# Metaformer layer on eight cores: the bias network's pre-activations as f16 matmuls, the first normalisation in halves, small vectors through a transpose, new engine orders

### What is the reference?

```python
def _relative_bias(h, w, w1, b1, w2, b2):            # hidden 192, 8 heads
    rel = (coords[:, None, :] - coords[None, :, :]) / (31, 31)
    hidden = gelu(rel @ w1 + b1)                     # exact gelu
    return transpose(hidden @ w2 + b2, (2, 0, 1))
def conv(x):                                          # (8, 384, 32, 32), n = 1024 tokens
    q, k, v = split_heads(tokens @ qkv_w + qkv_b)    # 8 heads of 48
    attn = softmax(q * scale @ k^T + _relative_bias)
    return (attn @ v) @ proj_w + proj_b
x = x + conv(layernorm over channels(x))
t = to_tokens(x)
# bitlinear: weights to +-1 by groups, output scaled by its group's largest value and clipped
t = t + bitlinear(gelu(bitlinear(layernorm(t), W1, b1)), W2, b2)
```

### What was edited?

- The hidden layer's pre-activations come from TensorE: f16 weights in a high and a low row (97 rows with the bias row, gain 32) against the f16 integer steps; six tiles of 128 x 1024 replace eight chunks of 96 x 1024, and ScalarE takes the gelu out of PSUM.
- x is loaded in halves of the tokens, and the first normalisation, and the first three projections' first halves, run half by half. The variances add the three channel blocks in PSUM instead of on VectorE.
- The qkv weights are loaded by channel block, V's part last. GpSimd makes the high part of the q and k weights and VectorE the rest in one operation (before: ScalarE, VectorE and GpSimd in three).
- Small vectors (b1, proj_b, b2, the q and k bias, the flag) are loaded as rows and turned by one transpose.
- All four bias transfers of pair 0 are issued by one queue; pair 1's follow the turned vectors.
- All engines' orders are new; two of the last weight loads change places.

```diff
 PE_ORDER = order("""
-    qkh0.0 qkh1.0 qkh0.1 qk0.0 qk1.0 qk0.1 m0.0 m0.1 m0.2 m0.3 v0 m0.4 m0.5 m0.6 m0.7 v1 ct0 m1.0 m1.1 v2 s0.0 s0.1
-    s0.2 s0.3 m1.2 qkh1.1 m1.3 qk1.1 v3 m1.4 s0.4 ...
+    pre0 pre1 pre2 mean0.0 pre3 var0.0 pre4 mean0.1 rstd0.0 ta0 pre5 ta1 tb0 ta2 ta3 qka0.0 tb1 qkb0.0 qka1.0 turn
+    var0.1 qkb1.0 qka0.1 qkb0.1 rstd0.1 qkc0.0 qkc1.0 qkc0.1 qk0.0 qk1.0 qk0.1 v0 v1 qkh1.1 qk1.1 m0.0 v2 m0.1 m0.2
+    m0.3 v3 m0.4 m0.5 m0.6 m0.7 m1.0 qkh0.2 ct0 qk0.2 qkh1.2 qk1.2 m1.1 s0.0 m1.2 s0.1 s0.2 ...
...
             for k in range(KC):
-                sp.dma_start(t[:, k, :], x_v[:, k, :]).then_inc(x_in[k], 16)
+            for f in range(2): for k in range(KC):
+                    sp.dma_start(t[:, k, half(f)], x_v[:, k, half(f)]).then_inc(x_in[f][k], 16)
+            sp.dma_start(wtmp[:, 0, 0:2 * C], wqkv[:, 0, 0:2 * C]).then_inc(wqkv_in[0], 16)
...
+            for n, vector in zip(VECTORS, (b1, proj_b, b2)):
+                sp.dma_start(vectors[at:at + n, :], vector.rearrange("(k p) -> k p", p=P)).then_inc(S["vec_in"], 16)
...
-            load_bias(sp, 0, range(RT // 2))
+            load_bias(sp, 0, range(RT))
+            read(sp, ("turn",))
             load_bias(sp, 1, range(RT))
-            sp.dma_start(b1s[:, :], b1.rearrange("(k p) -> p k", p=P)).then_inc(S["late_in"], 16)
...
 tensor
+        def hidden_inputs(q):
...
+            for e in range(2):
+                for k in range(2):
+                    for i, to in enumerate(parts):
...
+                        last = nc.tensor.matmul(buf[to, half(e)], w1p[:, k, P:MLP] if b else w1p[:, k, 0:P],
+                                                step.to_broadcast([TERMS, TDY, PITCH]), start=k == 0, stop=k == 1)
...
+            if ln == 0:
+                for k in range(KC):
+                    pe.wait_ge(S["sq_ready"], f * KC + k + 1)
+                    for i in range(HT2):
...
+                        last = nc.tensor.matmul(buf[:, i:i + 1], sq[0][:, k, at:at + P], mean_w[:, 0:1],
+                                                start=k == i == 0, stop=(k, i) == (KC - 1, HT2 - 1))
...
-        for c in range(TCH):
-            table_chunk(c)
-        for f in range(2):
-            means(0, f)
...
 scalar
-        for c in range(TCH):
-            act.wait_ge(pre_ready[c % 2], c // 2 + 1)
-            nc.scalar.activation(hid[c], pre[c].rearrange("p a y x -> p a (y x)"), ACT.Gelu).then_inc(S["hid_ready"], 1)
...
+        for q in range(3):
+            hidden_out(q)
+        for k in range(KC):
+            square(0, 0, k)
+        hidden_out(3)
+        deviation(0, 0)
+        hidden_out(4)
+        for k in range(KC):
+            high_part(0, 0, k)
+        hidden_out(5)
+        for k in range(KC):
+            square(0, 1, k)
+        table_of(ACT.Sqrt)
+        deviation(0, 1)
...
 vector
-        for c in (0, 2, 4, 6):
-            pre_chunk(dve, nc.vector, c)
-        for f in range(2):
-            channel_sum(0, f)
...
-        lift(slice(0, 2 * C), KC)
...
+        channel_sum(0, 0)
+        for k in range(KC):
+            centred(0, 0, k)
+        channel_sum(0, 1)
+        inverse(0, 0)
+        weights_rest(0)
+        for k in range(KC):
+            normalise(0, 0, k)
+        for k in range(KC):
+            centred(0, 1, k)
+        for s in range(1, KC):
+            weights_rest(s)
+        dve.wait_ge(S["b2_in"], 16 * RT)
+        table_out(0)
+        for k in range(1, KC):
+            rest(0, 0, k)
+        table_out(1)
```

More of the change, by code:

```diff
@@ L54 @@
 TDY = HALF // PITCH
+GAIN = 32.0
+STEP = GAIN / (HT - 1)
+TERMS = 3 * 32 + 1
+HIDDEN = ((0, 0), (0, 1), (1, 0), (0, 2), (0, 3), (1, 1))
+VECTORS = (FK, KC, KC)
+ROWS = sum(VECTORS) + 2 * PAIRS
 RING = 3
@@ new lines @@
+POOL_ORDER = order("""
+    s0.1 s0.4 s1.1 s1.4 s2.1 s2.4 s3.1 parts0 s3.4 fold0.0 fold0.1 fold0.2 pads s4.1 parts1 s4.4 s5.1 parts2 s5.4
+    fold1.0 fold1.1 fold1.2 s6.1 s6.4 parts3 parts4 s7.1 split parts5 s7.4 parts6 rest1.0.0 parts7 rest1.1.0""")
+PLACES_FIRST = {("pre", 0): 0, ("pre", 1): 1, ("pre", 2): 2, ("mean", 0, 0): 0, ("pre", 3): 1, ("pre", 4): 2,
+                ("mean", 0, 1): 0, ("rstd", 0, 0): 1, ("pre", 5): 2, ("qka", 0, 0): 1, ("qka", 1, 0): 0, ("turn",): 2,
+                ("qka", 0, 1): 2}
@@ L150, in bank_of @@
     return at if n < len(PIECES) - 1 else slice(at.start - HALF, at.stop - HALF)
-WITH_TILE = ("qkh", "v", "m", "ct", "s", "rb", "gsum", "lot", "pa", "pb", "mean", "var", "rstd", "ot", "fa", "fb", "gam")
+WITH_TILE = ("pre", "turn", "qka", "qkh", "v", "m", "ct", "s", "rb", "gsum", "lot", "pa", "pb", "mean", "var", "rstd", "ot", "fa", "fb", "gam")
 def ring_places():
     places, uses, count = {}, [0] * (RING + 2), [0, 0]
-    for step in FIRST + PE_ORDER + LATE:
-        if step[0] not in WITH_TILE:
+    for step in PE_ORDER + LATE:
+        if step[0] not in WITH_TILE or step == ("var", 0, 0):
             continue
-        small = step in (("ot", LAST), ("rb", LAST)) or step[0] in ("mean", "var", "rstd") and step[1:] == (1, 1)
-        slot = RING + count[1] % 2 if small else count[0] % RING
-        places[("qk", *step[1:]) if step[0] == "qkh" else step] = (slot, uses[slot])
+        small = step in (("ot", LAST), ("rb", LAST), ("var", 0, 1), ("rstd", 0, 1)) or \
+            step[0] in ("mean", "var", "rstd") and step[1:] == (1, 1)
+        slot = PLACES_FIRST.get(step, RING + count[1] % 2 if small else ROTATION[count[0] % RING])
+        places[("qk", *step[1:]) if step[0] in ("qka", "qkh") else step] = (slot, uses[slot])
         uses[slot] += 1
-        count[small] += 1
+        count[small] += step not in PLACES_FIRST
     return places
@@ L213, in program @@
     rc, sums = (sbuf(n, [P, 2, HT2]) for n in ("rc", "sums"))
[L214 to L217, removed]
+    qkb, qkb_cs = (sbuf(n, [P, 2 * PAIRS]) for n in ("qkb", "qkb_cs"))
+    cols_in = sbuf("cols_in", [P, ROWS + 1])
+    b1s, pb, b2s = (cols_in[:, at:at + n] for at, n in ((0, FK), (FK, KC), (FK + KC, KC)))
+    flag = cols_in[:, ROWS:ROWS + 1]
+    hi, lo, used = (sbuf(n, [P, 1]) for n in ("hi", "lo", "used"))
     am = sbuf("am", [P, 2, 2 * FK + 1])
@@ L249, in program @@
     CH = 2 * HALF
[L250 to L253, removed]
+    hid = [made[:, q * CH:(q + 1) * CH] for q in range(len(HIDDEN))]
     tab_s = zp_flat[:, 4 * N:4 * N + 2 * HALF].rearrange("p (r n) -> p r n", r=2)
[L255 to L262, removed]
+    small = made[:, len(HIDDEN) * CH:]
+    w1r = small[0:1, 0:2 * MLP].rearrange("p (k n) -> p k n", k=2)
+    b1r = small[64:65, 0:MLP]
+    small = small[:, 2 * MLP:]
+    w1p = small[0:TERMS, 0:MLP].bitcast(F16).rearrange("p (k n) -> p k n", k=2)
+    small = small[:, MLP:]
+    steps = small[0:TERMS, 0:HT].bitcast(F16)
+    small = small[:, HT:]
+    b2c = small[:, 2:3]
+    w2p = small[:, 4:4 + 2 * 32].rearrange("p (a n) -> p a n", a=2)
+    small = small[:, 4 + 2 * 32:]
+    vectors = small[0:ROWS, 0:P]
+    live_row = small[0:1, P:P + 1]
     wp = qk_flat[:, 2 * N:2 * N + PAIRS * C].rearrange("p (k n) -> p k n", n=C)
@@ L301, in program @@
     S = {n: sem("s_" + n) for n in names}
-    x_in = [sem(f"x_in{k}") for k in range(KC)]
-    pre_ready = [sem(f"pre_ready{i}") for i in range(2)]
+    x_in = [[sem(f"x_in{f}{k}") for k in range(KC)] for f in range(2)]
+    wqkv_in = [sem(f"wqkv_in{k}") for k in range(KC)]
     raw_in = [sem(f"raw_in{i}") for i in range(2)]
@@ L312, in taken @@
         eng.wait_ge(free[slot], c + 1)
-        if slot >= RING and c == 0:
-            eng.wait_ge(S["osb_ready"], UNITS - 1 + slot - RING)
+        if slot >= RING:
+            if c == 0:
+                eng.wait_ge(S["tab_ready"], slot - RING + 1)
+            elif c == 1:
+                eng.wait_ge(S["osb_ready"], UNITS - 1 + slot - RING)
         return tiles[slot], ready[slot]
@@ new lines, in _ @@
+            wqkv = qkv_w.rearrange("(k p) n -> p k n", p=P)
+            sp.dma_start(wtmp[:, 0, 0:2 * C], wqkv[:, 0, 0:2 * C]).then_inc(wqkv_in[0], 16)
+            sp.wait_ge(S["pads"], 2)
+            sp.dma_start(w2p[:, 0, 0:HEADS], mlp_w2[0:P]).then_inc(S["mlp2_in"], 16)
+            for hh in range(2):
+                sp.dma_start(w2p[seat(hh), 1, 0:HEADS], mlp_w2[P:MLP]).then_inc(S["mlp2_in"], 16)
+            for k in range(1, KC):
+                sp.dma_start(wtmp[:, k, 0:2 * C], wqkv[:, k, 0:2 * C]).then_inc(wqkv_in[k], 16)
@@ new lines, in _ @@
+            sp.wait_ge(S["qkb_pads"], 1)
+            at = 0
+            for n, vector in zip(VECTORS, (b1, proj_b, b2)):
+                sp.dma_start(vectors[at:at + n, :], vector.rearrange("(k p) -> k p", p=P)).then_inc(S["vec_in"], 16)
+                at += n
+            sp.dma_start(vectors[at:at + 2 * PAIRS, :].rearrange("c (h d) -> c h d", d=SEAT)[:, :, 0:D],
+                         qkv_b[0:2 * C].rearrange("(c h d) -> c h d", h=2, d=D)).then_inc(S["vec_in"], 16)
+            sp.dma_start(live_row, live_in).then_inc(S["vec_in"], 16)
@@ L503, in _ @@
```

(232 more changed lines are left out.)

153 lines of the change are left out of this document (56 added, 97 removed).

### Where does the old version spend its time?

One profiled execution on the slowest core, in us unless ns is written; L12 is line 12 of the kernel. 1 busy time (PEld: TensorE's weight loads), 2 busy tenths in 40 slices (PEclk: granted clock), 3 DMA queues, 4 the chain that ended last, 5 costly groups with the idle time before them and its releaser, 6 DMA issues.

```text
span 357.7 us, 4579 instructions; the slowest of 8 cores (352.6 to 357.7 us)
## 1 busy us (share of the span) xinstructions
PE 308.8 (86%) x1720; PEld 126.2 (35%) x1720; DVE 274.7 (77%) x405; ACT 195.4 (55%) x254; POOL 105.0 (29%) x96
## 2 busy tenths in 40 slices
PE   0758878999999997999799998789999999999960
PEld 0326323442332331232122332134355554544450
DVE  6997686679788777988979789654828776589957
ACT  3755420063555473667768777886552565597030
POOL 6806520022022022188702888165002010000001
PEclk9986986899999999999799999999989999999995
DMA  5929999001002796808943700000000000000004
GB/s 161 235 59 230 235 201 167 2 0 44 3 0 45 154 203 128 266 1 155 199 84 110 223 2 1 2 0 2 0 0 2 0 2 0 1 3 0 0 2 176
DMA packets 12902, 27.69 MB, mean 77 GB/s; under 512 B 7056, under 2 KB 9488, under 8 KB 11856
## 3 DMA queue, kind: packets, MB, share of 16 engines
q1 hardware_dynamic: 10432, 25.14, 30.1%
q10 hardware_dynamic: 2448, 2.26, 2.9%
HBM read 24.47 MB, written 1.70 MB: 73 GB/s over the span
## 4 chain that ended last, share of the span: by engine, by line
PE 57%; DVE 14%; ACT 9%; DMA 7%; issue 5%; POOL 4%; ACTq 2%; SPq 1%; DVEq 0%; POOLq 0%
PE acc L721 10%; PE ring L816 9%; PE ring L788 9%; PE ring L704 7%; PE ring L649 6%; DMA bias<-tab 6%; PE ring L768 5%; PE ring L669 5%; POOL xn L559 3%; ACT xn L943 3%; PE ring L687 3%; ACT zp L905 2%; DVE qk L385 2%; DVE ring L1092 2%; DVE prod L1132 1%
## 5 line engine op out<-in xcount | busy, mean ns | idle before, releaser
L1092 DVE CUSTOM_DVE_ANT_1 ring<-ring,bias 128x1024 f32<-128x1024 f32 x64 | 77.6, 1239 | 9.1 <-PE ring L687 6.5
L905 ACT ACTIVATE zp<-zp 128x1024 f32<-128x1024 f32 x64 | 66.1, 1050 | 22.6 <-issue 10.3
L721 PE MATMUL acc<-zp,v 128*64 128x512 f32 x256 | 69.9, 629 | 3.6 <-ACT zp L905 3.6
L583 POOL TENSOR_TENSOR zp<-zp,bias 128x1024 f32<-128x1024 f32 x16 | 37.8, 2364 | 107.9 <-ACT zp L898 107.9
L1099 DVE TENSOR_TENSOR zp<-ring,bias 128x1024 f32<-128x1024 f32 x48 | 57.9, 1220 | 10.1 <-PE ring L704 9.1
L704 PE MATMUL ring<-qk 64*128 64x512 f16 x384 | 50.8, 382 | 1.0 <-DVE qk L1069 0.4
L649 PE MATMUL ring<-xn,room 128*128 128x512 f16 x144 | 33.5, 380 | 1.5 <-DVE xn L376 1.1
L687 PE MATMUL ring<-qk 64*128 64x512 f16 x96 | 26.9, 400 | 8.1 <-DVE cm L1092 3.4
L788 PE MATMUL ring<-xn,room 128*128 128x512 f16 x144 | 31.7, 379 | 0.0
L704 PEld LDWEIGHTS ring<-qk 64*128 64x128 f16 x384 | 15.9, 95 | 37.5 <-issue 13.4
L898 ACT ACTIVATE zp<-ring 128x1024 f32<-128x1024 f32 x16 | 16.4, 1023 | 17.3 <-PE ring L704 15.7
(11 more groups left out here) (151 smaller groups left out, 457.9 us busy)
## 6 DMA issues: line engine op xcount, KB each, us to landing
bias<-tab SPq DMA_DIRECT2D x14, 952.0 KB, 17.7
room<-L_ffn_W SPq DMA_DIRECT2D x2, 2304.0 KB, 10.4
bias<-tab ACTq DMA_DIRECT2D x2, 952.0 KB, 14.6
room<-L_conv_qkv_w SPq DMA_DIRECT2D x1, 1728.0 KB, 10.3
t<-x SPq DMA_DIRECT2D x3, 512.0 KB, 6.4
out<-t SPq DMA_DIRECT2D x5, 256.0 KB, 2.2
qk<-L_conv_proj_w SPq DMA_DIRECT2D x2, 288.0 KB, 4.4
xo<-qk SPq DMA_DIRECT2D x4, 128.0 KB, 2.3
```

The lines of the kernel that those rows point to most:

```text
L583: nc.gpsimd.tensor_tensor(scores, scores, score_bias(u, j), ALU.add).then_inc(S["pool_added"], 1)
L721: last = nc.tensor.matmul(acc[SEAT * hh:SEAT * (hh + 1), f, :], v[:, j, 2 * p + hh, :], zp[:, (u * NT + j) % Z, hh, :], start=first, stop= ...
L905: nc.scalar.activation(probs(u, j), probs(u, j), ACT.Exp, scale=SCALE).then_inc(S["p_ready"], 1)
L1092: nc.vector.tensor_tensor_reduce(out=image(buf[:, :]), in0=image(buf[:, :]), in1=max_bias(u, hh, i), scale=1.0, scalar=-3.0e38, op0=ALU.ad ...
```

### How long did it take before?

| | before |
|---|---|
| median of 3 runs (lowest, highest) | 359.97 us (359.16, 360.27) |
| the profiled execution's own time | 359.84 us |
| its span on the slowest core | 357.7 us (cores: 352.6 to 357.7) |
| PE / PE weight load busy | 308.8 / 126.2 us |
| DVE / ACT / POOL busy | 274.7 / 195.4 / 105.0 us |
| DMA moved | 27.69 MB in 12902 packets |

### What was predicted before the run?

TensorE was taken to bound the middle (busy 34.91 of 35 us, 83 to 118 us). Moved work 9.8 us, earlier scores 2 and thinner stretch 1 gave 13 us; a quarter lost later, net 10: about 350 us, 341 to 358.

### What happened to the run time?

Run time went up by 2.0%.

The change made the kernel slower: 366.32 us (364.06 to 366.78, median of 4 runs) against 360.12 us for the kernel before. The ratio is 1.0205, with a 95% interval of 1.0157 to 1.0252. It is taken from the four executions in which the two dies ran alike (366.25, 366.39, 367.58 and 369.00 us); the profiled execution is not one of them, but its cores lie apart much as theirs do (10.9 us against 12.5 to 14.5 us). By their average the kernel lost 7.4 us; by the two medians the ratio would be 1.0172.

What follows compares the result with a forecast made beforehand.

Steps and rivals of the forecast that it cites:

- When scores start: End of startup: first scores near 45 us instead of 47.64, bias table no earlier than before; worth 2 us.
- What the work moved ahead is worth: TensorE before the first scores: one further projection (3.9 us) and two V tiles (2.9 us each), 9.8 us gained.
- Why the startup is late: Startup: additions leave VectorE and GpSimd, x's first half goes ahead without the second, first full projection at about 25 us.
- The thinner stretch: 50 to 72 us, behind the first scores, TensorE busy 18.33 of 22 us at clock 0.77: 1 us gained.
- The alternative: Startup: table behind mean, variance, inverse root leaves 6 us late, scores at 52 us, 363 us; slower had 0.15.

### Why was the prediction wrong?

The forecast was 350 us, faster; the kernel takes 366.32 us against 360.12, a ratio of 1.0205. What each step said, and what was found:

**When scores start.** The prediction let the bias table leave no earlier than before, put nothing down for its leaving later, and had the scores start near 45 us, 2 us sooner than before. This step failed, and it is the larger one. The table left at 29.3 to 35.3 us instead of 20.4 to 21.0, and the first row maxima, which need the bias and the scores, stood at 56.2 to 65.8 us instead of 49. With the new startup and the old engine orders the first scores were indeed made near there, at 45.5 to 48.8 us, but their maxima waited 6.7 to 11.5 us for the bias, and the kernel took 369.92 us against 359.31: 10.6 us from the startup alone. **The late table is the main cause of the outcome.** A smaller part is the way back: the four parts of the first pair's bias, now all in one queue, had landed 22.2 us after the first request, and 19.0 us after it in the kernel before (slowest core of each); whether the queue is the reason was not isolated.

**What the work moved ahead is worth.** The prediction booked 9.8 us of TensorE work, brought ahead of the first scores, as a gain. Its size was right (36 matmuls for V in 6.01 us and 18 of a projection in 4.05 us, 10.1 us), but its worth was not, so this step failed too. What the end hangs on is when the first row maxima start, since two pairs share the bias buffers: maxima and exponent inputs of units 0 and 1 must be through before pair 2's bias can be fetched, and from that request to the end both kernels need 237.5 to 242.5 us. In the kernel before, without a wait for the bias, two V tiles and one projection moved ahead of the first maxima made these 11 us later, the stretch behind them shrank by 6.7 us, and the kernel took 362.94 us against 359.31: a loss of 3.6 us. In that stretch VectorE is busy 53.1 of 66.1 us even before (TensorE 60.6), and the granted clock was 0.88 in it instead of 0.97; how much each of the two keeps back is open. With the new startup, where the first maxima wait for the bias in any case, the moved work fills that wait and does help, but by some 3 us and not by 9.8: a ratio of 1.0205 with it, 1.0298 with the old orders. All the new orders on the old startup cost 5.1 us (364.31 against 359.19). So the two costs, 10.6 and 5.1 us, do not add up; together they came to 7.4 us.

**Why the startup is late.** The prediction said that the additions leave VectorE, that the first half of x goes ahead, and that its first full projections stand at about 25 us. The first two are true: the channel sum began at 7.6 us instead of 14.4. But the first three matmuls of a projection stood at 26.2 to 32.5 us, and the first nine in a row at 32.4 to 39.2 us. The step left out where the work went. In the first 37 us TensorE was busy 31.9 us instead of 19.1, and it works off its list in order: table matmuls behind the first half's variance and inverse root, the second half's variance behind the first projections. On the core that did best (2), at a granted clock of 0.91 between 9 and 27 us, the table still left 8.8 us later than before, while the first three projections ended at 44.0 us, 3.7 us sooner than before's 47.7. So there the table is what the new list delays. Putting it first only moves the loss: with the table put ahead of the normalisation it left at 25.7 to 28.0 us, but the second half of x came still later, the first maxima stood at 66.8 to 68.6 us, and the kernel took 372.25 us.

**The thinner stretch.** The 1 us expected from 50 to 72 us cannot be told apart from the rest: TensorE was busy 18.43 of 22 us there at a clock of 1.00, against 18.33 at 0.77 before, and by then the kernel was late.

**The cores part.** Nothing in the prediction spoke of this. Before, the first maxima of the eight cores lay within 0.7 us, and after within 9.6 us, in the order of the times at which the table left with small exceptions. Two reasons are read from the traces. The bias network's small vector reaches ScalarE's first step on it at 4.4 us on core 2 and 7.1 us on core 3, so that 2.7 of the 6.0 us between these cores' tables are there before the first matmul on the chain. And the startup now hangs on TensorE's clock. The slower core (3) and the faster (2) in the same kernel, after:

```profile
16.93 5.23 PE L673 MATMUL ring<-mean_w,zp 128*128 128x1 f32 x24
...
39.22 4.00 PE L715 MATMUL ring<-xn,room 128*128 128x512 f16 x9
```
```profile
14.13 2.84 PE L673 MATMUL ring<-mean_w,zp 128*128 128x1 f32 x24
...
32.37 2.10 PE L715 MATMUL ring<-xn,room 128*128 128x512 f16 x9
```

The same nine matmuls took 4.00 us on one and 2.10 us on the other, the same 24 small ones 5.23 and 2.84: near the ratio of the two levels of the clock, 1.2 and 2.4 GHz. The Trainium skill, page "TensorE: Matmul & The Clock Gate", section "Wait — 56ns, not 53.3ns?", gives 426.7 ns for 512 columns at the lower level and about 216 ns at the higher; the trace comes near both (4.00 / 9 = 444 ns and 2.10 / 9 = 233 ns, with the last one's end in them). In 9 to 27 us the granted clock was 0.50 on core 3 and 0.91 on core 2. The kernel's time is that of its slowest core, so the spread counts in full. No run held the clock fixed: how the startup's 10.6 us divide between the longer list and the clock is open. The 8.8 us by which the table is later even on core 2, at a clock of 0.91, against 15.0 us on core 3, point to the list for the larger part.

**The alternative.** The prediction's own slower way (the table hangs behind mean, variance and inverse root, leaves 6 us late, scores at 52 us, 363 us; slower had 0.15) had the mechanism; the table was 9 to 15 us late instead of 6, and the first scores stood at 53.7 to 63.2 us. It deserved a larger chance, since the new order list shows the table's first matmul behind the first inverse root, and its last behind the first projection.

### What carries over to other kernels?

Before counting work moved ahead as a gain, find the event on which a later transfer or buffer hangs (here the first maxima, then the return of the bias buffer), and ask whether the move delays it: the chain to that event is what must get shorter, not the idle time of an engine. Work taken from a busy engine lands in another's in-order list, so the new list has to be walked through step by step for the result that is needed first, here the table, whose bias is complete 24 us (before) to 28 us (after) after it starts to leave for DRAM. A startup that leans on TensorE leans on its clock, and eight cores then no longer arrive together.

### What did the runs show of the hardware?

Before, with the additions on VectorE and GpSimd, the granted clock was 0.90 to 0.98 in 9 to 27 us and 0.50 to 0.66 in 27 to 36 us; all tables left within 0.7 us of each other, and so did the first maxima. With TensorE on the chain, the changed kernel, each core with its own image, had a granted clock between 0.50 and 1.00 in 9 to 27 us, and tables 6.0 us apart. A granted clock near full in a window is also no proof of full speed: on cores 1 and 5 the window reads 1.00 there, and yet eight matmuls of the inverse root took 1.91 us, against 1.05 us for the same eight on core 4.
